# The fourth edge loop of a graph network: coefficients laid out by edge in the third loop, nine wide products, a scan out of PSUM, four columns by TensorE

## What was changed

In the third loop each chunk's coefficients are loaded, already laid out by edge on the host, split by VectorE into three bf16 parts in four operations of 225 columns (the last two into parts 2 and 3) and stored by ScalarE's queue to DRAM; in the fourth loop SyncE's queue loads them back as 108 rows of 800. The transpose and the split leave the fourth loop. Its 18 steps of 400 columns become 9 steps of 800 columns over two pairs of banks; the spreads and couples stay as 18 each. The two scans of 400 columns read PSUM; ScalarE's copy is gone. The transpose of the next chunk's rows moves ahead of the scan. Four columns instead of three go by TensorE, with two tile buffers instead of three, and the first tile of each chunk stands between the first two spreads and the first couple. The diff, cut:

```diff
-PE_COLS = ((6,) * RING, (4,) * RING, (7, 7, 7, 7, 8), (3,) * RING)
+PE_COLS = ((6,) * RING, (4,) * RING, (7, 7, 7, 7, 8), (4,) * RING)
 PE_MAX = max(max(c) for c in PE_COLS)
-BIT_BUFS = (3, 2, 3, 3)
-TILE_BUFS = (3, 4, 4, 3)
+BIT_BUFS = (3, 2, 3, 2)
+TILE_BUFS = (3, 4, 4, 2)
...
-        sh_parts, shT = u[:, 0:CH // 2].bitcast(BF16), u[:, CH // 2:CH].bitcast(BF16)
-        sh_rest = d[:, 0:J * SH].rearrange("p (j c) -> p j c", c=SH)
+        sh_parts = u[:, :].bitcast(BF16)[:, 0:3 * J * SH].rearrange("p (k e) -> p k e", k=3)
+        sh_rest = d[:, 0:J * SH]
+        shT = [row[0:SH_ROWS, h * HALF:(h + 1) * HALF].bitcast(BF16) for row in (u, d, Z) for h in range(2)][0:RING]
...
-        banks = [ctx.enter_context(nc.psum_tensor(f"bank{b}", [P, 512], F32)) for b in range(6)]
-        bcast = banks[0:3]
-        tile_banks = banks[3:6] + banks[0:2]
+        bank_rows = ctx.enter_context(nc.psum_tensor("bank_rows", [P, 6, 512], F32))
+        banks = [bank_rows[:, b, :] for b in range(6)]
+        bcast = [bank_rows[:, 2 * b:2 * b + 2, 0:HALF] for b in range(2)]
+        tile_banks = [banks[4], banks[5], banks[3], banks[0], banks[1]]
...
+                if l == 3:
+                    sp.wait_ge(sh_stored, 16 * NCH + START)
...
-                        if l == 3:
+                        if l == 2:
                             sp.wait_ge(edge_used[r], t + (TURNS + START))
                             sp.dma_start(edge_in[:, r, 0:J * SH], sh_c[c].rearrange("o p c -> (o p) c")).then_inc(edge_loaded[r], 16)
+                        if l == 3:
+                            sp.wait_ge(bcast_ready, t * (RING * SH) + (r * SH + START))
+                            sp.dma_start(shT[r], sh_split[c].rearrange("o k (g e) -> (o k g) e", e=CH)).then_inc(shT_loaded[r], 16)
...
+                    act.wait_ge(sh_made, t * RING + (r + 1))
+                    act.dma_start(sh_split[bass.ds(t * RING + r, 1)].rearrange("o k (p e) -> (o p) k e", p=P), sh_parts).then_inc(sh_stored, 16)
...
-                    act.wait_ge(weighted_used[2], t * (6 * RING) + (6 * r + 6 + START))
-                    nc.scalar.activation(s_sb.rearrange("p (a c) -> p a c", a=2), acc[:, :, 0:HALF], ACT.Copy).then_inc(msg_copied, 1)
...
-            def spread(c, n):
-                pe.wait_ge(weighted_ready[n % 3], c * 6 + (n // 3 + START))
+            def spread(t, r, n):
+                pe.wait_ge(weighted_ready, t * (RING * SH) + (r * SH + max(n - 1, 0) + START))
                 if n == 0:
-                    pe.wait_ge(shT_ready, c + 1)
-                half_n = slice((n % 2) * HALF, (n % 2 + 1) * HALF)
-                nc.tensor.matmul(bcast[n % 3][:, 0:HALF], sel[:, n // 2, :], shT[:, half_n],
-                                 start=True, stop=True).then_inc(bcast_ready[n % 3], 1)
-            def couple(c, n):
-                pe.wait_ge(weighted_ready[n % 3], c * 6 + (n // 3 + 1 + START))
+                    pe.wait_ge(shT_loaded[r], t * 16 + 16)
+                for a in range(2):
+                    last = nc.tensor.matmul(bcast[n % 2][:, a, :], sel[0:SH_ROWS, n, :], shT[r][:, a * HALF:(a + 1) * HALF],
+                                            start=True, stop=True)
+                last.then_inc(bcast_ready, 1)
+            def couple(t, r, n):
+                pe.wait_ge(weighted_ready, t * (RING * SH) + (r * SH + n + 1 + START))
                 if n == 0:
-                    pe.wait_ge(msg_copied, c + START)
-                nc.tensor.matmul(acc[:, n % 2, 0:HALF], bd_t[:, n // 2, :], weighted[n % 3][:, 0:HALF],
-                                 start=(n // 2 == 0), stop=(n // 2 == SH - 1)).then_inc(weighted_used[n % 3], 1)
+                    pe.wait_ge(msg_scanned, t * (2 * RING) + (2 * r + START))
+                for a in range(2):
+                    last = nc.tensor.matmul(acc[:, a, 0:HALF], bd_t[:, n, :], weighted[n % 3][:, a * HALF:(a + 1) * HALF],
+                                            start=(n == 0), stop=(n == SH - 1))
+                last.then_inc(weighted_used, 1)
             gather_first(3)
-            with pe.Fori(0, NCH) as c:
-                gather_next(3, c, range(1))
-                for n in range(3):
-                    spread(c, n)
-                for n in range(2 * SH):
-                    couple(c, n)
-                    if n in (2, 8):
-                        gather_next(3, c, [1 + n // 8])
-                    if n + 3 < 2 * SH:
-                        spread(c, n + 3)
+            with pe.Fori(0, TURNS) as t:
+                for r in range(RING):
+                    ahead = tiles(3, r + 1, range(PE_MAX))
+                    spread(t, r, 0)
+                    spread(t, r, 1)
+                    gather_tile(3, t, ahead[0], per_turn[3])
+                    for n in range(SH):
+                        couple(t, r, n)
+                        if n + 2 < SH:
+                            spread(t, r, n + 2)
+                        if n in (2, 4, 6):
+                            gather_tile(3, t, ahead[n // 2], per_turn[3])
...
+                    v.wait_ge(edge_loaded[r], use(2, t) * 16)
+                    v.wait_ge(sh_stored, t * (16 * RING) + (16 * r + START))
+                    sh_f = edge_in[:, r, 0:J * SH]
+                    then(nc.vector.tensor_copy(sh_parts[:, 0, :], sh_f))
+                    nc.vector.tensor_tensor(sh_rest, sh_f, sh_parts[:, 0, :], ALU.subtract).then_inc(edge_used[r], 1)
+                    v.wait_ge(edge_used[r], t + (TURNS + 1 + START))
+                    then(nc.vector.tensor_copy(sh_parts[:, 1, :], sh_rest))
+                    then(nc.vector.tensor_tensor(sh_parts[:, 2, :], sh_rest, sh_parts[:, 1, :], ALU.subtract))
+                    v.sem_inc(sh_made, 1)
...
-            sh3 = sh_parts.rearrange("p (j c) -> p j c", c=D)
-            link(nc.vector.memset(sh_parts, 0.0))
-            def split_sh(t, r, then):
-                r1 = (r + 1) % RING
-                v.wait_ge(edge_loaded[r1], 16 * (2 * TURNS + 1) if t is None else (t + (2 * TURNS + 1 + (r + 1) // RING)) * 16)
-                sh_f = edge_in[:, r1, 0:J * SH].rearrange("p (j c) -> p j c", c=SH)
-                then(nc.vector.tensor_copy(sh3[:, :, 0:SH], sh_f))
-                nc.vector.tensor_tensor(sh_rest, sh_f, sh3[:, :, 0:SH], ALU.subtract).then_inc(edge_used[r1], 1)
-                v.wait_ge(edge_used[r1], TURNS + 1 + START if t is None else t + (TURNS + 1 + (r + 1) // RING + START))
-                then(nc.vector.tensor_copy(sh3[:, :, SH:2 * SH], sh_rest))
-                then(nc.vector.tensor_tensor(sh3[:, :, 2 * SH:3 * SH], sh_rest, sh3[:, :, SH:2 * SH], ALU.subtract))
-                if t is not None:
-                    v.wait_ge(bcast_ready[2], t * (6 * RING) + 6 * (r + 1))
-                nc.vector.transpose(by_edge(shT), sh_parts).then_inc(shT_ready, 1)
-            split_sh(None, -1, link)
             pick_first(3)
-            pick_after = [[(2 * SH * (k + 1)) // (n + 1) for k in range(n)] for n in PE_COLS[3]]
-            steps3 = steps[0]
-            per_chunk3 = 4
-            with v.Fori(0, TURNS) as t:
+            def next_rows(t, r):
+                r1, more = (r + 1) % RING, (r + 1) // RING
+                v.wait_ge(rows_gathered[1][r1], gathers(3, t, r1, more))
+                v.wait_ge(picked, tile_no(tile_base, 3, t, first_tile(3, r + 2)))
+                nc.vector.transpose(by_edge(hT), rows[:, r1, :]).then_inc(rows_used[r1], 1)
+                v.wait_ge(rows_used[r1], use(3, t, START + more))
+            def tensor_product(t, r):
+                for n in range(SH):
+                    at = r * SH + n
+                    v.wait_ge(bcast_ready, t * (RING * SH) + (at + 1 + SPREAD_START))
+                    v.wait_ge(weighted_used, t * (RING * SH) + (at + START))
+                    nc.vector.tensor_tensor(weighted[n % 3].rearrange("p (a c) -> p a c", a=2), bcast[n % 2],
+                                            hT.rearrange("p (a c) -> p a c", a=2), ALU.mult).then_inc(weighted_ready, 1)
+                    if n in (2, 4, 6, 8):
+                        pick_next(3, t, r, [n // 2 - 1])
+                v.wait_ge(weighted_ready, t * (RING * SH) + ((r + 1) * SH + START))
+            def scan_messages(t, r):
+                v.wait_ge(weighted_used, t * (RING * SH) + ((r + 1) * SH + 2 + START))
+                v.wait_ge(dwin_loaded[r], use(3, t) * (16 * G))
+                for a in range(2):
+                    half_a = slice(a * HALF, (a + 1) * HALF)
+                    carried = O[:, (HALF if a else CH) - 1:HALF if a else CH]
+                    nc.vector.tensor_tensor_scan(O[:, half_a], keeps[r][:, half_a], acc[:, a, 0:HALF], carried,
+                                                 ALU.mult, ALU.add).then_inc(msg_scanned, 1)
+                    v.wait_ge(msg_scanned, t * (2 * RING) + (2 * r + a + 1 + START))
+                v.sem_inc(keep_used[r], 1)
+                v.wait_ge(outs_stored[r], t * 16 + (3 * TURNS * 16 + START))
```

(76 more changed lines are left out.)

## The program it belongs to

```python
# layer 3 of 4: plain sum, then a 32x32 weight
agg = segment_sum(X[src], dst, N);  x = x + agg @ W
# layer 4 of 4: tensor product of 9 edge coefficients (1 + 3 + 5) with the source's features
src = node_irreps[edge_index[0]]
for idx, (le, ln, lo) in enumerate(COMBOS):            # 6 combinations
    base = einsum('ijk,ei,emj->emk', CG[le, ln, lo], sh[le], feats[ln])
    msg[lo] += einsum('io,eik->eok', W[idx], base)
agg0 = segment_sum(msg[0].reshape(E, M), tgt, N)
agg1 = segment_sum(msg[1].reshape(E, 3 * M), tgt, N)
```

## Baseline

| what | value |
|---|---|
| time, median of 3 | 15431.13 us (15427.35 to 15431.3) |
| profiled execution | 15422.06 us, span 15420.2 us |
| busy: TensorE, VectorE, GpSimd, ScalarE | 10893.8, 12501.2, 11231.8, 3272.8 us |
| couple, fp32, 128x400 (L606 PE) | x4500, 567 ns each |
| spread, bf16, 128x400 (L599 PE) | x2250, 357 ns each |
| product, 128x400 (L1097 VectorE) | x2250, 570 ns each |
| product of 128x800 in the first loop (L822 VectorE) | x125, 996 ns each |
| transpose of the bf16 coefficients (L1073 VectorE) | x126, 3902 ns each |
| scan of 128x800 (L1021 VectorE) | x250, 1911 ns each |
| pick of one tile: L728, L707, L734 (VectorE) | 621, 615, 962 ns each |

### Its profile

One profiled execution on the slowest core, in us unless ns is written; L12 is line 12 of the kernel. 1 busy time (PEld: TensorE's weight loads), 2 busy tenths in 40 slices (PEclk: granted clock), 3 DMA queues, 4 the chain that ended last, 5 costly groups with the idle time before them and its releaser, 6 DMA issues.

```text
span 15420.2 us, 162701 instructions
## 1 busy us (share of the span) xinstructions
PE 10893.8 (71%) x46057; PEld 8572.7 (56%) x46057; DVE 12501.2 (81%) x15705; ACT 3272.8 (21%) x3654; POOL 11231.8 (73%) x10471
## 2 busy tenths in 40 slices
PE   6777777772555555555479999998577777777774
PEld 5666666661444444444378888887344444444443
DVE  8888888884889988988888888888677777777775
ACT  1222222220323323332222222222011111111110
POOL 6777777777777777777767777777766666666654
PEclk9888988886777777777689999999788888888887
DMA  3223332221222222222122222221211111111111
GB/s 96 76 71 83 83 83 75 72 81 39 72 69 72 67 74 66 72 66 74 49 56 59 59 57 55 59 59 46 41 44 41 41 40 38 42 41 41 40 40 26
DMA packets 805734, 911.87 MB, mean 59 GB/s; under 512 B 378556, under 2 KB 623796, under 8 KB 805448
## 3 DMA queue, kind: packets, MB, share of 16 engines
q1 hardware_dynamic: 381232, 427.97, 10.2%
q0 software_dynamic: 334944, 173.74, 8.0%
q10 hardware_dynamic: 89400, 308.84, 5.0%
HBM read 589.30 MB, written 320.30 MB: 59 GB/s over the span
## 4 chain that ended last, share of the span: by engine, by line
POOL 54%; issue 20%; PE 17%; DVE 8%; DMA 0%; ACT 0%; DVEq 0%; POOLq 0%; SPq 0%; ACTq 0%
POOL rows L401 52%; PE acc L606 10%; PE bank L535 5%; PE bank L599 2%; POOL outs L411 2%; DVE work L1021 2%; DVE outs L1024 1%; DVE work L1091 1%; DVE work L1097 1%; DVE rows L734 1%; POOL q_edges L381 1%; DVE work L1069 0%; DVE work L1070 0%; DVE work L1067 0%; DVE work L1066 0%
## 5 line engine op out<-in xcount | busy, mean ns | idle before, releaser
L401 POOL DMA_INDIRECT rows<-h_table,idx x9975 | 10747.6, 1077 | 3815.1 <-issue 3693.5
L535 PE MATMUL bank<-h_parts,one_hot 128*128 128x448 f32 x35630 | 8159.9, 389 | 819.7 <-ACT one_hot L440 817.5
L535 PEld LDWEIGHTS bank<-h_parts,one_hot 128*128 128x128 f32 x35630 | 7072.0, 200 | 1922.4 <-issue 1146.2
L440 ACT ACTIVATE one_hot<-bit_hot 128x896 fp32r<-128x896 bf16 x1876 | 1756.0, 949 | 5843.5 <-DVE bit_hot L707 5837.7
L606 PE MATMUL acc<-work,bd_t 128*128 128x400 f32 x4500 | 2128.3, 567 | 823.7 <-DVE work L1097 823.7
L734 DVE TENSOR_REDUCE rows<-tile_rows 128x32 f32<-128x448 f32 x2545 | 2449.4, 962 | 0.0
L1097 DVE TENSOR_TENSOR work<-bank,work 128x400 f32<-128x400 f32 x2250 | 1242.6, 570 | 911.7 <-PE bank L599 887.3
L728 DVE TENSOR_TENSOR tile_rows<-bank,h_mask 128x448 f32<-128x448 f32 x2545 | 1579.3, 621 | 296.8 <-DVE h_mask L716 62.2
L606 PEld LDWEIGHTS acc<-work,bd_t 128*128 128x128 f32 x4500 | 903.4, 213 | 1444.1 <-DVE work L1097 944.7
L581 PE MATMUL acc<-work,group_ones 128*128 128x400 f32 x500 | 379.2, 913 | 1452.8 <-DVE work L959 1452.8
L440 ACT ACTIVATE one_hot<-work 128x896 fp32r<-128x896 bf16 x683 | 650.8, 953 | 2498.1 <-DVE work L707 2498.1
(11 more groups left out here) (175 smaller groups left out, 6659.9 us busy)
## 6 DMA issues: line engine op xcount, KB each, us to landing
rows<-h_table,idx POOLq DMA_INDIRECT x9975
sums<-outs ACTq DMA_DIRECT2D x375, 400.0 KB, 2.4
dwin<-keep_rows SPq DMA_DIRECT2D x1500, 100.0 KB
attn<-outs ACTq DMA_DIRECT2D x125, 800.0 KB, 3.3
dwin<-dst_w SPq DMA_DIRECT2D x500, 100.1 KB
edge_in<-pattern_c SPq DMA_DIRECT2D x125, 400.0 KB
q_edges<-work ACTq DMA_DIRECT2D x25, 2000.0 KB
edge_in<-q_edges SPq DMA_DIRECT2D x125, 400.0 KB
```

What stands on the lines that cost most here:

```text
L401: nc.gpsimd.indirect_dma_start(out=rows[:, r, j * D:(j + 1) * D], out_offset=None, in_=h_table[:, :], in_offset=bass.IndirectOffsetOnAxis( ...
L440: nc.scalar.activation(one_hots[i % TILE_BUFS[l]][:, :, :], bit_hots[i % BIT_BUFS[l]], ACT.Copy).then_inc(one_hot_cast, 1)
L535: last = nc.tensor.matmul(tile_banks[b][:, 0:H0 * D], one_hots[b][:, h1, :], h_parts[:, part, h1 * H0 * D:(h1 + 1) * H0 * D], start=(h1 == ...
```

## Expected

TensorE and VectorE in turns were taken to bound the fourth loop. Saving 3.5 us in each of 125 chunks there and charging the third loop 25 us gave 15431 - 440 + 25 = 15016 us; predicted 15010 us, between 14840 and 15190 us.

## Timing with the edit

Run time went down by 1.5%.

The changed kernel takes 15197.22 us, median of 4 runs (15186.57 to 15202.79), against 15429.24 us for the kernel before, measured beside it (15426.66 to 15431.3). The ratio is 0.9849, 95% interval 0.9832 to 0.9866: 232 us faster. The forecast was 15010 us, between 14840 and 15190 us. The direction holds; the gain is little more than half of what was forecast.

The account below looks back on a forecast made before the run.

Parts of the forecast that it names:

- TensorE and VectorE bound the fourth loop in turns, not GpSimd: Fourth loop: TensorE and VectorE alternate as the bound; GpSimd's 21 gathers at 1.33 us need 28 us, just below 29.9 us.
- 27.4 us of TensorE's work per chunk: Fourth loop, changed kernel: 18 steps taking 15.0 us plus four tiles at about 3.1 us each.
- the product of 800 columns: Fourth loop, VectorE: nine products per chunk at 0.996 us each, 9.0 us instead of 10.3 us.
- the wait that stays: Fourth loop, behind the last tile: VectorE's chain of about 9 us against TensorE's 6.5 us leaves some 2.5 us.
- the price of the clock behind that wait: Fourth loop: 0.6 us per chunk added for couples that at times still run at the slower pace.
- 9.7 us of its chunk waits: Fourth loop before the change: the rest of 34.0 us after 15.0 us of steps and 9.3 us of tiles.
- The slower side named ahead: Fourth loop stays at 33.8 us per chunk, third pays its whole 1.8 us: 15631 us; chance of slower 0.03.
- the chunk before: Fourth loop before the change: a chunk takes 34.0 us, from one row transpose to the next.
- the third loop: Gains 1.6 us of VectorE work per chunk, nearly all absorbed by waits; charged 0.2 us per chunk, 25 us.

## Afterwards

### Why the prediction was right in direction and wrong in size

**The cause of the measured gain.** The change is 232 us faster because TensorE stands still for VectorE for a shorter time at the head of each chunk in the fourth loop. The bf16 transpose of 3.9 us and the split of 1.6 us are gone from there. In the chunks looked at TensorE's wait for the first product fell from 5.17 to 3.27 us, and its wait of 1.33 us for the transposed coefficients went away. Over the loop its waits for VectorE fell from 974 to 463 us, while a fourth tile raised its busy time by 274 us; the fourth loop, with the node work ahead of it, went from 4527 to 4287 us. The gain is a balance: the old loop with four TensorE columns and two buffers, and nothing else of the change, took 15771.88 us, 341 us more than the kernel before. So the other parts together brought 575 us, and 341 us of that paid for the fourth column. Which of these parts (the split moved away, nine wide products, the scan out of PSUM, the earlier row transpose) brought how much was not tried; that it is the head of the chunk is read from the waits.

**Open: whether the fourth column pays in the changed kernel.** GpSimd would have to fetch 22 columns per chunk without it. At its pace in the third loop (751 gathers in 1000 us, 1.33 us each) that is an estimated 29.3 us, less than the 32.9 us that a chunk now takes, and TensorE would be rid of a tile of about 3 us. No run went back to three columns.

**Right: TensorE and VectorE bound the fourth loop in turns, not GpSimd.** The forecast took 27.4 us of TensorE's work per chunk as the floor, a wait for VectorE on top, and GpSimd just below. With 12 of the 14 matmuls of one tile left out the changed kernel fell by 181 us, to 15016.55 us; had GpSimd been the bound, it would have stayed. It fell by 1.4 us per chunk, and not by the whole 2.7 us that 12 of 14 matmuls take, because part of it came back as waits for VectorE: ahead of its couples TensorE then waited 545.6 us in all instead of 479.8 us.

**Right: the product of 800 columns.** Its time was taken as 996 ns from the first loop and measured 986 ns.

**Too small: the wait that stays.** It was forecast at 2.5 us per chunk and measured 3.27 us in the chunk looked at, 0.77 us more, which is 96 us over 125 chunks. The chain was the one named: a pick, two transposes, the scans and the first product. In the next chunk it took 9.4 us from the end of the last tile to the first couple, against 9 us forecast, and TensorE had 6.2 us of work beside it, against 6.5 us.

**Wrong: the price of the clock behind that wait.** The forecast charged 0.6 us per chunk "for couples that at times still run at the slower pace". This is the step that failed. In the chunk looked at the granted clock was 1.00 before the wait and 0.50 and 0.53 for 6.2 us behind it, and four couple instructions took 3.03 us instead of 1.51 us; they took over 2.2 us in 123 of 125 chunks, so this was the rule and not something that happens at times. Shortening the wait from 5.17 to 3.27 us did not take that away. With 16 idle matmuls (nobody reads their results) put into the wait, the clock stayed at 1.00, the same instructions took 1.61 us, and the kernel took 14989.17 us, 208 us less than the changed kernel though it does more. That is 1.7 us per chunk for the clock, against 0.6 us, or 138 us over 125 chunks. The Trainium skill, "TensorE: Matmul & The Clock Gate", section "What's actually happening", says that the array's clock is gated by how busy the engine has lately been, with 1.2 GHz when idle. The trace agrees: 1.00, then 0.50 after a wait in which TensorE was busy for 0.06 of 3.30 us.

The price could have been read from the kernel before. The forecast called 9.7 us of its chunk waits: 34.0 us less 24.3 us of work at full pace. Besides the 5.17 us ahead of the first couple the trace has only these two waits of TensorE in that chunk:

```profile
13150.27 0.94 PE L606 MATMUL acc<-work,bd_t 128*128 128x400 f32 x2 [0.54 <-DVE work L1097]
...
13157.59 0.68 PE L599 MATMUL bank<-work,sel 128*128 128x400 bf16 x3 [1.33 <-DVE work L1073]
```

That makes 7.0 us of waits. The other 2.7 us were spent in work at a lower clock: behind the wait of 5.17 us the granted clock was 0.50 for 4.1 us and 0.87 for the next 3.7 us, which by itself costs about 2.5 us. The forecast took this price for waiting time.

**How the miss adds up.** The fourth loop gained 240 us instead of 440 us, 200 us short. The clock explains 138 us of it and the wait 96 us. The other way, TensorE's own work was less than the 27.4 us forecast: in the kernel with idle matmuls two neighbouring first couples lie 30.1 us apart, of which 2.9 us are the idle matmuls and 0.5 us a wait, so 26.7 us are work, about 85 us less over 125 chunks. Some 50 us stay unexplained; a part is half clock in the first chunk of each turn of five, which the idle matmuls did not take away. Outside the fourth loop, the third came out 32 us better than charged, and 28 us came on top ahead of it. (The two profiled executions lie 219 us apart, the medians 232 us.) The terms taken from single chunks are estimates.

**The slower side named ahead came half true.** The forecast's strongest way to a slower kernel was that the wait would still halve the pace at 3.9 us per chunk, a figure for which it showed no row. The half clock stayed, at 1.7 us per chunk, and without the other half, a third loop that pays for the split.

**Not quite right: the chunk before.** The forecast took 34.0 us per chunk from two neighbouring transposes inside a turn. Over a whole turn of five chunks it is 34.7 us, as VectorE pauses once per turn (3.81 and 4.48 us ahead of the first transpose). The changed kernel has that pause too (21.6 us in six turns, 3.6 us each), so it all but cancels in the difference.

**Better than forecast: the third loop.** It was charged 25 us for the split. It took 7 us less than before: VectorE's wait for gathered rows fell from 83.7 to 5.7 us in 1000 us, and GpSimd kept its pace.

**Missed: 27.6 us ahead of the third loop.** The changed kernel starts the third loop 27.6 us later, though none of the work of the first two loops changed. In the second loop (5000 to 7000 us) one gather took 1151 ns on the mean against 1139 ns, and VectorE's wait for gathered rows ahead of that loop's row transpose rose from 415.6 to 443.2 us over 125 chunks, which is the whole 27.6 us. All three kernels made from the changed one (with idle matmuls, with two products early, with a tile cut) show it: second-loop gathers at 1148 to 1150 ns, the third loop opened at 7802 to 7812 us. The old loop with four columns does not (1140 ns, 7779.85 us). So it belongs to the program and not to the run. Why was not tried and stays open; what those kernels share is the one-piece PSUM allocation, the order of the tile banks and the new DRAM tensor, besides the loops' new code.

### What to carry to other kernels

A wait on TensorE costs its own length and the slow clock behind it, and the second part does not shrink in step with the first: read the granted clock in a few stretches around the wait, and either take the wait down until the matmuls behind it run at full pace, or fill it. Here 16 idle matmuls in the wait brought 208 us. Starting two products ahead of the scan cut the wait from 3.3 to 1.9 us and brought 309 us, more than the rebuilt loop had gained (232 us), and even then part of the matmuls behind it ran at half clock. When a chunk's time is split into full-speed work and a rest, add up the waits in the trace as well: here they held 7.0 of 9.7 us, and the granted clock told where the other 2.7 us went. Work moved into another loop is free only as far as the engine that takes it waits there for another, and that wait can be read off beforehand (83.7 us in 1000 us held the whole split).

### What the runs showed of the hardware that was not expected

TensorE's clock can be held up by matmuls whose results nobody reads: 16 bf16 matmuls of 400 columns in each chunk made the program 208 us faster. A wait of 1.9 us was followed twice by full and once by half clock in three chunks in a row, with waits within 0.05 us of each other. Over all 125 chunks of that kernel four couple instructions took under 1.7 us behind the wait in 40 chunks and 2.8 to 3.03 us in 16. So the price of a wait is not a fixed one.
